# Two graph attention layers on Trainium2: three edge buffers, rows of s by DMA, half the masks in PSUM, sums over x on VectorE

## The diff under test

- There are three pairs of edge buffers in place of two. The third lies in the room of `xT` up to head 8, and later in that of `adj_rows`. Signs and edges of a head are ordered four tile steps (half a head) sooner, so they begin twelve tile steps ahead of the head in place of eight.
- TensorE spreads the row of s for the first head only. For each unit one transpose turns s and d, VectorE copies the result to SBUF, a DMA stores it to memory of the device, and one DMA a head loads the row into all partitions of one of three row buffers in SBUF, which the signs read.
- `s_ps` in PSUM then holds a copy of the first four of eight mask tiles, made once a unit by VectorE; half of the edge operations read their mask there.
- The sums over x go from ScalarE to VectorE, in unit 0 as four parts while the data come in.

```diff
+ROW_BUFS = 3
...
-        sT = [sb(f"sT{q}", [P, N], bf16) for q in range(B)]
+        sT = sb("sT", [P, N], bf16)
+        turned_s = sb("turned_s", [P, P], fp32)
+        rows = [sb(f"rows{k}", [P, N], fp32) for k in range(ROW_BUFS)]
+        s_home = nc.dram_tensor("s_home", (UNITS, 2 * H, N), fp32, kind="Internal").ap()
...
+        x_part = sb("x_part", [P, PAIRS, F], fp32)
         x_spread = sb("x_spread", [P, F, P], fp32)
-        x_passed = sb("x_passed", [P, F, N], fp8)
...
+        near_mask = s_ps[:, :].bitcast(int32)
...
+        def edge_rooms(room):
+            both = room.bitcast(fp8).rearrange("p (k t n) -> p k t n", k=2, t=T)
+            return both[:, 0], both[:, 1]
+
+        EARLY_ROOM = edge_rooms(xT[:, :, :, :].rearrange("p t k n -> p (t k n)"))
+        LATE_ROOM = edge_rooms(adj_rows[:, :, :].rearrange("p t n -> p (t n)"))
+        EDGE_BUFS = 3
+        LAST_EARLY = H
+
+        def edge_bufs(G):
+            k = G % EDGE_BUFS
+            if k == EDGE_BUFS - 1:
+                return EARLY_ROOM if G <= LAST_EARLY else LATE_ROOM
+            return neg[k], pos[k]
...
-        SUM_X = [(2, 3, 5, 6), *([SLOTS * k + s for s in (43, 44, 45, 46)] for k in range(UNITS - 1))]
+        SUM_X = [(-1, -1, -1, -1), (20, 28, 36, 44), *([SLOTS * k + s for s in (46, 50, 54, 58)] for k in (1, 2))]
...
-        GUARD_A, GUARD_T, GUARD_B, GUARD_TOP, GUARD_C, TURN_S, COPY_S, EXPS = 46, 48, 49, 50, 51, 52, 53, 55
-        FACTORS, ROW_0 = 56, 56
+        GUARD_A, TURN_S, COPY_S, GUARD_T, GUARD_B, GUARD_TOP, GUARD_C, EXPS = 46, 47, 48, 49, 50, 51, 52, 54
+        FACTORS = 55
...
+        LEAD = 4
+
+        def edge_jobs(offsets, G, it):
+
+            here = T * G + it
+            return [(n, k) for n in (G + 1, G + 2) if n < HEADS for k, f in enumerate(offsets)
+                    if (T * (n - 1) + f if n > 1 else (f + LEAD) * 2 // 3) == here]
...
+            def store_s(u):
+
+                sp.wait_ge(turned_copied, u + 1)
+                sp.dma_start(s_home[u].rearrange("c (t n) -> t c n", t=T), turned_s[:, :]).then_inc(s_stored, 16)
+
+            def load_row(G):
+
+                u, h = divmod(G, H)
+                sp.wait_ge(s_stored, 16 * (u + 1))
+                wait(sp, signed, signs_by_act(G - ROW_BUFS, T) if G > ROW_BUFS else 0)
+                line = s_home[u, h:h + 1].to_broadcast([P, N])
+                sp.dma_start(rows[G % ROW_BUFS][:, :], line)\
+                  .then_inc(rows_in[G % ROW_BUFS], 16)
...
             for t in range(T):
+                if t == 2:
+                    store_s(0)
+                if t >= 2:
+                    load_row(t - 1)
                 load_adj(1, t)
+            load_row(H - 1)
...
+            for u in range(1, UNITS):
+                store_s(u)
+                for h in range(H):
+                    if u - 1 >= B and 3 <= h < 3 + PAIRS:
+                        store_out(u - 1, h - 3)
+                    load_row(H * u + h)
...
-                    act.wait_ge(s_rows, G + 1)
-                    wait(act, attended, T * (G - 1))
-                nc.scalar.activation(neg[G % 2][:, t, :], s_ps[:, :], ACT.Sign,
+                    if G == 0:
+                        act.wait_ge(s_rows, 1)
+                    else:
+                        act.wait_ge(rows_in[G % ROW_BUFS], 16 * ((G - 1) // ROW_BUFS + 1 if G % ROW_BUFS else G // ROW_BUFS))
+                    wait(act, attended, T * (G - EDGE_BUFS + 1))
+                    if G == EDGE_BUFS - 1:
+                        act.wait_ge(low_ps, T)
+                        act.wait_ge(high_ps, T)
+                        act.wait_ge(x_summed, F)
+                    if G == LAST_EARLY + EDGE_BUFS:
+                        act.wait_ge(mask_copied, 2 * T)
+                        act.wait_ge(score_ps, 2)
+                        act.wait_ge(columns_squared, 2 * F)
+                nc.scalar.activation(edge_bufs(G)[0][:, t, :], s_ps[:, :] if G == 0 else rows[G % ROW_BUFS][:, :], ACT.Sign,
                                      bias=sd[graph(u)][:, t, H + h:H + h + 1], saturate=False).then_inc(signed, 1)
...
-            def sum_x(u, k):
-
-                if layer(u) == 0:
-                    for pair in range(PAIRS):
-                        act.wait_ge(xT_loaded[u][pair], 16)
-                else:
-                    act.wait_ge(xT_copied, T * (u - B + 1))
-                wait(act, x_summed, F * (u - 1) + k + 1)
-                wait(act, x_sums_spread, u)
-                nc.scalar.activation(x_passed[:, k, :].rearrange("p (t n) -> p t n", t=T), xT_rooms[u][:, :, k, :], ACT.Copy, saturate=True,
-                                     accum_out=x_sum[:, k:k + 1]).then_inc(x_summed, 1)
...
-            SIGNS = {0: (0, 1), 2: (2,), 3: (3, 4), 4: (5,), 5: (6,), 6: (7,)}
+            SIGNS = [f - LEAD for f in (0, 0, 2, 3, 3, 4, 5, 6)]
...
-                        if h < H - 1 or prep:
-                            for t in SIGNS.get(it, ()):
-                                sign_tile(G + 1, t)
-                            if it in PART:
-                                high_part(G + 1, PART[it])
+                        for n, t in edge_jobs(SIGNS, G, it):
+                            sign_tile(n, t)
+                        if it in PART and (h < H - 1 or prep):
...
+            def part_sum(k):
+
+                dve.wait_ge(xT_loaded[0][k], 16)
+                nc.vector.tensor_reduce(x_part[:, k, :], xT[:, k * PAIR:(k + 1) * PAIR].rearrange("p t k n -> p k t n"),
+                                        AX.XY, ALU.add).then_inc(x_parted, 1)
+
+            def sum_x(u, k):
+
+                if u == 1:
+                    for pair in range(PAIRS):
+                        dve.wait_ge(xT_loaded[u][pair], 16)
+                else:
+                    dve.wait_ge(xT_copied, T * (u - B + 1))
+                dve.wait_ge(x_sums_spread, u)
+                nc.vector.tensor_reduce(x_sum[:, k:k + 1], xT_rooms[u][:, :, k, :], AX.XY, ALU.add).then_inc(x_summed, 1)
+
+            def join_sums():
+
+                dve.wait_ge(x_parted, PAIRS)
+                nc.vector.tensor_reduce(x_sum[:, :], x_part[:, :, :].rearrange("p a k -> p k a"), AX.X, ALU.add)\
+                  .then_inc(x_summed, F)
+
...
-            def copy_sT(u):
-                dve.wait_ge(sT_ps, u + 1)
-                nc.vector.tensor_copy(sT[graph(u)][:, :].rearrange("p (t n) -> p t n", t=T), tiles_of(sT_bank(u)[:, :]))\
+            def copy_sT():
+                dve.wait_ge(sT_ps, 1)
+                nc.vector.tensor_copy(sT[:, :].rearrange("p (t n) -> p t n", t=T), tiles_of(acc[1][:, :]))\
                   .then_inc(sT_copied, 1)
+
+            def copy_turned(u):
+
+                dve.wait_ge(turned_ps, u + 1)
+                wait(dve, s_stored, 16 * u)
+                nc.vector.tensor_copy(turned_s[:, :], turned_bank(u)[:, 0:P]).then_inc(turned_copied, 1)
...
-                return (b[:, tiles, :].bitcast(int32) for b in (neg[G % 2], pos[G % 2], mask[graph(G // H)]))
+                n32, p32, m32 = (b[:, tiles, :].bitcast(int32) for b in (*edge_bufs(G), mask[graph(G // H)]))
+                if G > 0 and tiles.stop <= NEAR_TILES:
+                    n = N // 4
+                    m32 = near_mask[:, tiles.start * n:tiles.stop * n].rearrange("p (t n) -> p t n", n=n)
+                return n32, p32, m32
+
+            def near_masks(u):
+
+                if u == 0:
+                    dve.wait_ge(signed, T - V_SIGNS)
+                else:
+                    dve.wait_ge(edges, NCHUNK * H * u - NCHUNK + NEAR_TILES // CHUNK)
+                    dve.wait_ge(mask_copied, T * (graph(u) + 1))
+                nc.vector.tensor_scalar(near_mask, mask[graph(u)][:, 0:NEAR_TILES, :].rearrange("p t n -> p (t n)").bitcast(int32),
+                                        0, None, ALU.bitwise_or).then_inc(near_masked, 1)
...
-            EDGES_AT = {1: 0, 3: 1, 4: 2, 6: 3}
+            EDGES_AT = [f - LEAD for f in (1, 3, 4, 6)]
...
-                        if ahead and it in EDGES_AT:
-                            neg_edges(G + 1, EDGES_AT[it])
+                        chunks = edge_jobs(EDGES_AT, G, it)
+                        for n, c in chunks:
+                            if c == 0 and (n == 1 or n % H == 0):
+                                near_masks(n // H)
+                            neg_edges(n, c)
                         if ahead and it == 4:
...
-            def rows_of_s(G):
-
-                u, h = divmod(G, H)
-                if h == 0:
-                    pe.wait_ge(sT_copied, u + 1)
-                if G == 0:
-                    pe.wait_ge(select_loaded, 16)
-                    pe.wait_ge(squares_read, PAIRS)
-                else:
-
-                    pe.wait_ge(signed, signs_by_act(G - 1, T))
-                    if G == 1:
-                        pe.wait_ge(signed_v, V_SIGNS)
...
-                for k, edge in enumerate((pos[G % 2], neg[G % 2])):
```

(75 more changed lines are left out.)

53 lines of the change are left out of this document (35 added, 18 removed).

## What the kernel has to compute

```python
def gat(x, A, W, a_src, a_dst, b):              # H = 8 heads of 64, N = 1024 nodes, D = 512
    h = x @ W                                   # split into heads: [H, N, 64]
    scores = (h . a_src)[:, :, None] + (h . a_dst)[:, None, :] + b
    scores = leaky_relu(scores, 0.2)
    att = softmax(where(A > 0, scores, -big), axis=-1)
    return att @ h                              # heads side by side
# layer 0 (bias b, relu on the result):
x = layernorm(x + relu(gat(x, adj, W_proj, att_src, att_dst, b_att)))
# layer 1 (no bias, no relu):
x = layernorm(x + gat(x, adj, W, a1, a2, 0))
```

## Baseline

| | before |
|---|---|
| time, median of 3 runs | 532.23 us (531.9 to 533.59) |
| the profiled execution's own time | 530.47 us |
| its span on the slowest core | 528.7 us |
| TensorE matmul busy | 458.6 us (87%) |
| VectorE busy | 411.0 us (78%) |
| ScalarE busy | 392.4 us (74%) |
| GpSimd busy | 200.8 us (38%) |
| chain that ended last, by engine | TensorE 47%, VectorE 25%, ScalarE 13%, issue 7%, DMA 4% |

### Profiler output for the unedited kernel

How to read it: one execution, slowest core, us unless ns; L and a number is a source line. 1 busy time by engine, 2 the same in 40 slices (tenths; PEclk the granted TensorE clock), 3 DMA queues, 4 the chain that set the end, 5 groups by cost and what they waited for, 6 DMA issues and landing times.

```text
span 528.7 us, 20317 instructions; the slowest of 8 cores (521.4 to 528.7 us)
## 1 busy us (share of the span) xinstructions
PE 458.6 (87%) x9038; PEld 420.0 (79%) x9038; DVE 411.0 (78%) x822; ACT 392.4 (74%) x538; POOL 200.8 (38%) x285
## 2 busy tenths in 40 slices
PE   1897689999888959899979999999979999888680
PEld 1786579998878959899869899999869899787670
DVE  0237557666976789887978898887888998999995
ACT  2146497776686697999797879998897879986704
POOL 0006313323323533645414636443235536664203
PEclk9999699999998879999989999999989999889795
DMA  7999102202004000000000000000000002110004
GB/s 219 319 310 313 64 12 73 49 36 82 2 3 161 2 1 4 2 2 3 2 3 2 2 2 3 4 4 2 2 3 2 2 3 82 42 43 2 2 3 159
DMA packets 11158, 26.85 MB, mean 51 GB/s; under 512 B 1216, under 2 KB 3392, under 8 KB 10944
## 3 DMA queue, kind: packets, MB, share of 16 engines
q1 hardware_dynamic: 9968, 24.45, 14.3%
q10 hardware_dynamic: 1104, 1.12, 0.7%
HBM read 21.37 MB, written 4.19 MB: 48 GB/s over the span
## 4 chain that ended last, share of the span: by engine, by line
PE 47%; DVE 25%; ACT 13%; issue 7%; DMA 4%; POOL 2%; ACTq 0%; POOLq 0%; DVEq 0%
PE acc L983 24%; PE wide L1019 9%; ACT neg L463 8%; DVE neg L738 7%; DVE pos L745 5%; PE wide L1006 4%; DMA weight<-in_W 4%; PE misc L1006 3%; DVE xs L825 3%; DVE total L772 2%; DVE far L763 2%; ACT x_passed L541 2%; PE s_ps L956 2%; PE acc L1019 1%; PE wide L1067 1%
## 5 line engine op out<-in xcount | busy, mean ns | idle before, releaser
L463 ACT ACTIVATE neg<-s_ps,sd 128x1024 fp8e4<-128x1024 f32 x253 | 268.8, 1126 | 49.1 <-PE s_ps L956 49.1
L983 PE MATMUL acc<-y_parts,pos 128*128 128x65 f16 x4096 | 182.0, 197 | 22.4 <-DVE pos L745 16.7
L983 PEld LDWEIGHTS acc<-y_parts,pos 128*128 128x128 fp8e4 x4096 | 161.5, 100 | 40.1 <-DVE pos L745 19.1
L983 PE MATMUL acc<-y_parts,neg 128*128 128x65 f16 x4096 | 178.2, 196 | 0.0
L983 PEld LDWEIGHTS acc<-y_parts,neg 128*128 128x128 fp8e4 x4096 | 153.3, 99 | 0.0
L403 POOL TENSOR_TENSOR y<-h_ones,pvq 128x260 f32<-128x260 f32 x128 | 105.2, 844 | 111.9 <-DVE y_parts L751 88.1
L738 DVE SCALAR_TENSOR_TENSOR neg<-neg,mask 128x512 int32<-128x512 int32 x128 | 98.8, 772 | 41.9 <-ACT neg L463 41.3
L745 DVE TENSOR_TENSOR pos<-neg,mask 128x512 int32<-128x512 int32 x128 | 98.7, 771 | 2.9
L411 POOL TENSOR_TENSOR y_parts<-y,y_parts 128x260 f16<-128x260 f32 x64 | 53.2, 851 | 104.0 <-ACT y_parts L471 104.0
L763 DVE TENSOR_TENSOR far<-acc,pvq 128x195 f32<-128x195 f32 (+1 forms) x97 | 31.9, 328 | 24.6 <-PE acc L983 24.4
L1019 PE MATMUL wide<-weight,xT 128*128 128x272 f32 x160 | 43.2, 415 | 2.3 <-DMA weight<-in_W 2.3
(11 more groups left out here) (121 smaller groups left out, 425.8 us busy)
## 6 DMA issues: line engine op xcount, KB each, us to landing
adj_rows<-in_adjT SPq DMA_DIRECT2D x16, 512.0 KB, 8.9
xs<-in_x SPq DMA_DIRECT2D x8, 512.0 KB, 7.3
out_x<-xs SPq DMA_DIRECT2D x8, 512.0 KB, 2.7
xT<-in_xT SPq DMA_DIRECT2D x4, 512.0 KB, 12.3
xs<-in_xT SPq DMA_DIRECT2D x4, 512.0 KB, 16.6
weight<-in_W SPq DMA_DIRECT2D x3, 512.0 KB, 19.3
adj_rows<-in_W1T SPq DMA_DIRECT2D x1, 1024.0 KB, 4.9
neg<-in_W0T SPq DMA_DIRECT2D x1, 512.0 KB, 6.8
```

What stands on the lines that cost most here:

```text
L463: nc.scalar.activation(neg[G % 2][:, t, :], s_ps[:, :], ACT.Sign, bias=sd[graph(u)][:, t, H + h:H + h + 1], saturate=False).then_inc(signe ...
L983: last = nc.tensor.matmul(acc[bank % ACCS][:, at:at + KD], edge[:, t, cols], y_parts[G % 2][:, k, t, part], start=(t == 0 and part == 0), ...
```

## On the chip

Change in run time: -3.1%.

| | before | after | ratio, 95% interval |
|---|---|---|---|
| time, median of 4 runs | 532.49 us | 515.55 us | 0.9685 [0.9664, 0.9706] |
| profiled execution, span | 528.7 us | 513.4 us | |
| TensorE / VectorE / ScalarE busy | 458.6 / 411.0 / 392.4 us | 443.7 / 402.8 / 372.5 us | |

The account below looks back on a forecast made before the run. The prediction took TensorE to bound the first three units and VectorE the last. It summed 15 (row matmuls), 4 (start) and 4 us (last unit) to 23 us saved, so 509 us, 8 times in 10 between 497 and 522.

Parts of the forecast that it names:

- TensorE's row time: First three units: 62 of 64 row matmuls leave TensorE, whose busy time there is on the path; about 15 us saved.
- The early order: First three units: no price given; only in the last unit were edges made ahead with the third buffer priced, 4 us.
- Masks in PSUM: Four mask copies into PSUM cost VectorE some 4 us; the sum of 23 us holds no gain from these masks.
- The last unit: VectorE-bound: the third buffer lets one head's edges, eight operations, 6.2 us, be made ahead; taken as 4 us saved.
- The start: Start of unit 0: four of ScalarE's sixteen passes over x go, where signs are on the chain; 4 us saved.
- The sums on VectorE: 16 passes at about 1.3 us, some 21 us more for VectorE; the four early ones fall where it waits for data.
- The rows by DMA: Storing turned s and loading rows takes some microseconds, but rows are wanted twelve tile steps ahead; priced at nothing.

## Afterwards

### Why the forecast was near and its reasons were not

The prediction said 509 us with a range of 497 to 522; the time was 515.55. It took 23 us off where 16.9 came off. That the number lies in the range is luck: the three terms that made it were forecast at 15, 4 and 4 us and measured at 3 to 6, at most 2 and 0.4, and a part that had no price in the first three units, the earlier order of signs and edges, made most of the gain.

Below, a unit's mark is the first matmul for the mean of h, at tile step 11 of the unit's 64. "Core spans" are medians over cores with a mean granted clock near 0.95 in one profiled execution: 525.2 us for the kernel before, and 509.0 and 509.4 in the two profiles of the changed kernel, of which the second is used. Over all executions they are 526.0 and 528.9 us on two chips before, and 510.7 after.

**TensorE's row time, forecast at 15 us: measured 3 to 6.** The step that failed was to read "TensorE is busy 50.00 of 50 us" as "whatever leaves TensorE leaves the time". With the 62 row matmuls left out of the kernel before, and all waits for rows with them, it took 530.11 us beside 532.68, ratio 0.9955 [0.994, 0.997]; the three stretches between the marks of units 0 and 3 were 5.8 us shorter than in the trace of the kernel before, which is of another chip. With the matmuls put back unread into a variant of the changed kernel the same three stretches took 4.9 us longer, and the core spans 2.0 (3.6 over all executions). In the first of these runs TensorE's waits for edges rose from 16.7 to 26.4 us and ScalarE got 27.1 us of new waits for a free edge buffer. TensorE is fed by the in-order queues of the other engines: what leaves its full stretches comes back, for the most part, as gaps before edges.

**The early order, not priced in the first three units: this is the main cause.** With signs and edges ordered at the old tile steps, and the third buffer kept, the changed kernel's core spans were 521.2 us in place of 509.4, 11.8 us more (10.3 over all executions; the run was on another chip than the changed kernel's, which leaves about 3 us of doubt). 10.6 of them lie between the marks of units 0 and 1. In a variant without PSUM masks and with the row matmuls back, it cost 10.7 us. Between two cores compared over that stretch, 125.9 and 118.4 us long, TensorE idled 13.4 us against 9.1, and was busy 112.5 us against 109.3 with the same matmuls, at a granted clock of 0.93 against 0.96. In that stretch the changed kernel with the old order stalls like this (timeline of that run; start us, us, instruction, in brackets the idle time before it and its releaser):

```profile
143.00 0.41 DVE L700 TENSOR_REDUCE x_tops<-misc 128x1 f32<-128x256 f32 x1
...
143.47 2.51 PE L1113 MATMUL misc<-weight,xs 128*128 128x256 f32 x8 [2.84 <-DVE x_tops L700]
...
149.02 0.18 ACT L561 ACTIVATE sd<-wide 128x16 f32<-128x16 f32 x1 [8.44 <-PE wide L1126]
...
150.06 0.36 DVE L870 TENSOR_TENSOR far<-acc,pvq 128x195 f32<-128x195 f32 x1 [3.71 <-PE acc L1090]
```

VectorE is busy with fills (the mean of h for rows without an edge) and reads TensorE's squares late; TensorE waits 2.84 us for that and then runs two projections before it goes on with the attention; ScalarE stands 8.44 us before the copy of a projection, with the signs of the next head behind that copy in its queue; and VectorE, which could make edges of those signs, idles 3.71 us for the attention. Each engine has work that could go on, behind work that can't. With the early order ScalarE's longest wait for a projection in this stretch was 3.0 us on the core looked at. That the longer lead lets the edges outlast such a stall is my reading of these lines; that the order is worth 10 to 12 us is measured. By the kernel's code it needs the third pair of buffers, since two pairs hold only the head at work and the next. The third buffer without the order gives less: on one chip, over all executions, 521.0 against 526.0 us before, with the other parts of the change in it. The order without the third buffer wasn't tried.

**Masks in PSUM, priced at nothing in the sum: 4 to 6 us.** With all masks back in SBUF the core spans were 515.8 us, 6.4 more (4.0 over all executions), and 3.1 of them lie in the last unit, where VectorE sets the pace. On the slowest core of the changed kernel the edge operations take 681 ns with a PSUM mask and 780 with one in SBUF; GpSimd's products of the same size took 905 ns in the run with the masks in SBUF and 785 in the changed kernel (844 before the change). The gain is in the overlap: on core 3 an edge operation took 679 ns with an SBUF mask while GpSimd was idle and 851 while it worked, and with a PSUM mask 680 and 678. The Trainium skill, page "SBUF — State Buffer", section "Who interferes with whom", has a VectorE instruction with two SBUF inputs contend with a GpSimd instruction that reads SBUF. By that rule both engines gain from one input in PSUM, and the trace agrees with these numbers.

**The last unit, forecast at 4 us from one head's edges made ahead: measured 0.4.** The stretch from its mark to the last matmul was 77.7 us before and 77.3 after. With the old order put back alone it was 77.2, so the edges made ahead gave nothing here. With masks in SBUF it was 77.8 with the old order and 80.5 with the early one: the early order cost 3 us there, and the masks in PSUM took that back. Waits of TensorE in that unit, before the change and after it:

```profile
PE acc L983 <- DVE pos L745: 8.9, 5, 2.5
...
PE acc L983 <- DVE y_parts L751: 2.3, 1, 2.3
```

```profile
PE acc L1090 <- DVE y_parts L858: 14.9, 4, 6.7
```

TensorE no longer waits for edges, but for the low parts of the scaled h, which VectorE makes in its queue behind edges that now belong to a later head. With the old order put back alone the waits were for edges again, 11.1 us, and 1.7 for the low parts. The earlier order moved the wait to the operand that was not moved with it.

**The start, forecast at 4 us: measured nothing at unit 0's mark.** The stretch to it has the same median, 77.9 and 77.8 us. From the first sign to the mark the changed kernel took 32.7 us against 35.0, so about 2 us may be the passes' that left ScalarE. But its first sign came at 45.2 us against 42.9. The four sums of 1.21 us that now lie on VectorE ahead of it aren't shown to be the reason: with the row matmuls alone left out of the kernel before, and no such sums, the first sign came at 45.1 us in that execution. What delays it stays open.

**The sums on VectorE, priced at nothing in the sum: 5.7 us paid.** The estimate of 1.3 us each came near (1.21 measured), though the row that it was drawn from, 416 ns for 256, would give 1.7 us by length alone. That the sums would be free was wrong: the twelve of units 1 to 3, 14.5 us of VectorE, left out made the kernel 5.7 us faster on the same chip. The four mask copies took 4.9 us where 4 was said.

**The rows by DMA, priced at nothing: about 3 us.** The step that failed was that a row is wanted twelve tile steps ahead and is there by then: within a unit this mostly holds (on the slowest core ScalarE waited 6.2 us for a row at the start and 5.4 in the last unit), but at a border s itself is new, and store and first load stand before the signs, 8.7 to 10.5 us of ScalarE's idle time. With the first row taken from what the unit before had stored, two of the three waits went and the stretches with them gave 2.0 and 1.4 us. Those two waits, 9.9 and 9.0 us on one core of the changed kernel, were worth about a fifth of their length.

With order, masks and row matmuls all put back together, the kernel took 532.35 us beside 532.68 of the kernel before, ratio 0.9997 [0.9987, 1.0008]: what is left of the change has no net gain. If the sums and the wait for the first rows cost as much there as in the changed kernel, something in it must pay as much back, the third buffer or the passes that left ScalarE; which of them wasn't separated. How the three parts share the gain is open as well: one by one they cost 11.8, 6.4 and 2.0 us by the core spans, 20.2 in all, and 19.1 together; over all executions 10.3, 4.0 and 3.6, 17.9 in all, and 17.8 together; by the time of the slowest core 15.0 together, because the changed kernel's cores lie further apart. The order, masks and row matmuls one by one ran on another chip than the changed kernel and the run with all three, so that the near agreement of the sums may be chance.

### What to carry to other kernels

Before pricing work taken off an engine that looks full, take it alone out of the kernel and see whether the time moves; here 62 matmuls and 49 us of waits were worth 2.6 us, as a second wait (for a free buffer) stood behind the first. Where several in-order queues feed each other, the distance by which work is ordered ahead, with the buffers to hold it, can be worth more than the work itself, and everything that a step needs has to be moved ahead with it. And look at the least, median and longest of an instruction before explaining its mean: 780 against 681 ns here was not a slower operation but an operation that is slow only beside GpSimd.

### What the runs showed of the hardware

- With one operand in PSUM VectorE's two-tensor operation on 128 x 512 took 681 ns on average, against 780 with both in SBUF, and GpSimd's concurrent one 785 ns against 905. With both in SBUF it took 679 ns with GpSimd idle and 851 beside a GpSimd instruction; with one in PSUM 680 and 678.
- Copying 128 x 1024 int32 words of masks to PSUM took 1222 ns; VectorE's conversion of 128 x 1024 int32 in SBUF took 754.
- On one chip pairs of cores were granted less clock: in the run with all masks in SBUF, core 0 was granted 0.81 from 100 to 170 us, TensorE busy without a gap until 160, where core 3 was granted 1.00 until 160 us. The stretch between the marks of units 0 and 1 took 126.2 us on the two cores of the first kind against 117.0 on the others, and the later stretches at most 0.8 us more. The same ten microseconds on core 0 and on core 3 of that run:

```profile
130.00:140.00 10.00, 10.00 (x177) 9.05 (x174) 7.20 (x14) 7.53 (x12) 4.52 (x6) 0.81 0.31 109
```

```profile
130.00:140.00 10.00, 10.00 (x209) 9.34 (x206) 9.93 (x20) 7.01 (x10) 1.21 (x2) 1.00 0.02 4
```

  Both are busy all of the 10 us, and the second gets 209 matmuls done in place of 177, though not of quite the same mix. Between the marks of units 0 and 1, with the same matmuls, TensorE was busy 121.5 us on core 0 and 110.4 on core 3. A full busy share says nothing of the clock.
